# Four LSTM gates in a recurrence of 256 steps: gate sums on alternate halves of the PSUM partitions

### Which function is being tuned?

```python
x_proj = jnp.einsum('btd,gd->btg', x, W_ih) + b_ih + b_hh
def step(carry, xp):
    h, c = carry
    gates = xp + h @ W_hh.T
    i, f, g, o = jnp.split(gates, 4, axis=-1)
    c = jax.nn.sigmoid(f) * c + jax.nn.sigmoid(i) * jnp.tanh(g)
    h = jax.nn.sigmoid(o) * jnp.tanh(c)
    return ((h, c), h)
```

### What does the change do?

The sums of gates 0 and 2 stay on PSUM partitions 0 to 63, and those of gates 1 and 3 go to partitions 64 to 127, for the projections, the recurrent matmuls and ScalarE's reads. The results in SBUF stay on partitions 0 to 63. The warmers, which used banks 0, 2 and 4 in turn, now use banks 0 and 4, whose partitions 64 to 127 hold no gate. Order, count and sizes of all instructions are as before.

```diff
     def gate_bank(q, k):
         return m.bank[2 * q + k // AHEAD % 2]
 
+    def gate_rows(q):
+        return slice(q % 2 * C, (q % 2 + 1) * C)
+
     def gate_sums(q, k):
         at = k % AHEAD * B
-        return gate_bank(q, k)[0:C, at:at + B]
+        return gate_bank(q, k)[gate_rows(q), at:at + B]
...
-                nc.tensor.matmul(gate_bank(q, k)[0:C, 0:AHEAD * B], m.wi[:, q * C:(q + 1) * C], m.xseq[:, first],
+                nc.tensor.matmul(gate_bank(q, k)[gate_rows(q), 0:AHEAD * B], m.wi[:, q * C:(q + 1) * C], m.xseq[:, first],
                                  start=True, stop=False, skip_group_check=True)
...
                 for w in range(warmers):
-                    nc.tensor.matmul(m.bank[2 * (w % 3)][C:P, :], m.ones_b[:, 0:C], m.mask[:, 0:512],
+                    nc.tensor.matmul(m.bank[4 * (w % 2)][C:P, :], m.ones_b[:, 0:C], m.mask[:, 0:512],
                                      start=True, stop=True, skip_group_check=True)
```

### What does the profiler show before the change?

One profiled execution on the slowest core, in us unless ns is written; L12 is line 12 of the kernel. 1 busy time (PEld: TensorE's weight loads), 2 busy tenths in 40 slices (PEclk: granted clock), 3 DMA queues, 4 the chain that ended last, 5 costly groups with the idle time before them and its releaser, 6 DMA issues. The chain is left out here.

```text
span 1054.2 us, 18206 instructions
## 1 busy us (share of the span) xinstructions
PE 701.3 (67%) x5681; PEld 495.1 (47%) x5686; DVE 546.2 (52%) x1952; ACT 362.6 (34%) x1786; POOL 295.9 (28%) x318
## 2 busy tenths in 40 slices
PE   0051037449934888888888888884896768999900
PEld 0020035328823555555555555552575517899900
DVE  6150112157587555455554555547567864688821
ACT  0000013224534555555555555554453101333300
POOL 6773720274125000000000000000112057735665
PEclk9995569766776999999999999996896555999955
DMA  1195024312100200000000000000500000566612
GB/s 21 44 160 20 26 68 106 73 24 61 31 1 40 101 1 2 1 2 1 2 2 1 2 2 2 1 2 1 82 0 0 1 15 27 142 142 144 141 38 51
DMA packets 105242, 41.59 MB, mean 39 GB/s; under 512 B 94455, under 2 KB 100826, under 8 KB 104922
## 3 DMA queue, kind: packets, MB, share of 16 engines
q1 hardware_dynamic: 59450, 21.11, 8.7%
q0 software_dynamic: 8192, 7.37, 5.2%
q10 hardware_dynamic: 37536, 12.33, 4.7%
HBM read 20.60 MB, written 20.19 MB: 39 GB/s over the span
## 5 line engine op out<-in xcount | busy, mean ns | idle before, releaser
L1126 PE MATMUL bank<-mask,ones_b 128*64 128x512 bf16 x832 | 227.2, 386 | 0.0
L1114 PEld LDWEIGHTS bank<-ring,wh 128*64 128x64 f32 x2048 | 138.4, 137 | 167.1 <-DVE ring L1204 167.1
L1114 PE MATMUL bank<-ring,wh 128*64 128x16 f32 x2048 | 163.3, 212 | 52.9 <-DVE ring L1204 52.9
L819 POOL TENSOR_TENSOR an<-xc,rstd 128x128 f32<-128x128 f32 (+1 forms) x32 | 13.9, 442 | 472.6 <-POOLq L824 400.7
L592 ACT COPY xT<-bank 64x256 f32<-64x256 f32 x148 | 54.4, 368 | 155.2 <-PE bank L583 90.6
L1198 DVE TENSOR_TENSOR terms<-forget,cells 64x16 f32<-64x16 f32 x256 | 43.2, 169 | 101.1 <-ACT forget L1141 101.1
L1141 ACT ACTIVATE forget<-bank 64x16 f32<-64x16 f32 x256 | 45.5, 178 | 136.2 <-PE bank L1114 136.2
L1462 POOL DMA_INDIRECT rows_in<-xc,pos_i x64 | 62.5, 977 | 68.2 <-POOLq L1417 49.0
L1204 DVE TENSOR_TENSOR ring<-emit,tanc 64x16 f32<-64x16 f32 x256 | 43.0, 168 | 72.3 <-ACT tanc L1150 72.3
L1126 PEld LDWEIGHTS bank<-mask,ones_b 128*64 128x64 bf16 x832 | 70.4, 108 | 15.7 <-issue 5.5
L1150 ACT ACTIVATE tanc<-cells 64x16 f32<-64x16 f32 x256 | 55.4, 216 | 43.0 <-DVE cells L1201 43.0
(11 more groups left out here) (230 smaller groups left out, 1349.7 us busy)
## 6 DMA issues: line engine op xcount, KB each, us to landing
xb<-rows_in SPq DMA_DIRECT2D x76, 128.0 KB, 2.2
rows_out<-yb ACTq DMA_DIRECT2D x48, 128.0 KB
rows_in<-place SPq DMA_DIRECT2D x2, 1792.0 KB, 8.6
rows_in<-place ACTq DMA_DIRECT2D x4, 768.0 KB, 11.2
rows_out<-hT ACTq DMA_DIRECT2D x22, 128.0 KB, 2.6
late<-in_L_ffn_W SPq DMA_DIRECT2D x1, 2048.0 KB
late<-in_L_tok_rule_transform SPq DMA_DIRECT2D x1, 1600.0 KB, 26.8
rows_in<-xc,pos_i POOLq DMA_INDIRECT x64, 2.1
```

The lines of the kernel that those rows point to most:

```text
L1114: nc.tensor.matmul(gate_sums(q, k), m.wh[:, q * C:(q + 1) * C], m.ring[:, (k - 1) % RING, :], start=False, stop=True, skip_group_check=Tru ...
L1126: nc.tensor.matmul(m.bank[2 * (w % 3)][C:P, :], m.ones_b[:, 0:C], m.mask[:, 0:512], start=True, stop=True, skip_group_check=True)
```

### How long did it take before?

| what | value |
|---|---|
| three runs, us | 1062.98, 1073.92, 1062.79 (median 1062.98) |
| profiled execution, us | 1056.11 |
| its span, us | 1054.2 |
| TensorE busy in the span | 701.3 us (67%) |
| ScalarE busy | 362.6 us (34%) |
| VectorE busy | 546.2 us (52%) |
| granted clock, 400 to 500 us | 1.00 |

### Faster or slower?

The kernel now needs 5.4% more time.

The changed kernel takes 1122.57 us (median of four runs, 1120.15 to 1127.29), the kernel before 1063.1 us in the same comparison. The ratio is 1.0539, with a 95% interval of 1.0479 to 1.0599: 5.4% slower. The kernel before varies more than most, from 1063 to 1079 us in a later comparison, so the experiments are read by their ratios and above all by the recurrence alone, which a trace shows without the rest of the program.

The account below looks back on a forecast made before the run. The prediction took the recurrence's chain of dependent instructions, 256 steps of 1.49 us, as the bound. A gain of 0 to 5 us of 1063, likeliest a little under 3, and nothing elsewhere gave 1060.5 us, range 1052 to 1067.

Parts of the forecast that it names:

- The way to end slower that it named: Recurrence, TensorE: second gate's load delays first gate's second pass by 0.03 us a step, 8 us, 1071 us; chance 0.1.
- Weight loads beside matmuls: Recurrence, TensorE: one gate's loads run beside the previous gate's passes, a gate every 0.06 us in place of 0.115.
- ScalarE's own pace of about 0.117 us: Recurrence, ScalarE: the engine itself needs about 0.117 us between gate starts, so earlier sums for gates two and three hardly help.
- The bound on the gain: Recurrence, VectorE: product ends at 504.70, scan starts at 504.77; after 0.05 us handover at most 0.02 us a step, 5 us.
- The fourth gate off the path: Recurrence, ScalarE: the fourth gate's sigmoid starts 0.7 us ahead of its use, so it gains nothing.

### Why was the prediction wrong?

The forecast was a change within noise, 1060.5 us in a range of 1052 to 1067, and the kernel became 5.4% slower, 1122.57 us against 1063.1.

**The main cause.** ScalarE does not overlap two reads of PSUM when they take different halves of the partitions. With the gates alternating, each of its four activations starts 0.20 us after the one before, although one lasts only 0.178 us; within one half the starts are 0.117 us apart or less. The scan waits for the third gate, so two changes of half lie on each step's path: 2 x (0.205 - 0.117) = 0.175 us, times 256 steps 45 us. With the step's matmuls put back into one half and only ScalarE's reads (and the projections that feed them) alternating, the ratio to the kernel before was 1.0457; with only the step's matmuls alternating it was 0.9846; both kernels leave the recurrent part of two gates out of the result and have the changed kernel's instructions otherwise. With one change of half among the four gates it was 1.0219; with all four gates in the upper half it was 0.9962. The first to last forget sigmoid took, in these traces:

| what alternates | recurrence, us | mean step, us |
|---|---|---|
| nothing (before) | 380.3 | 1.492 |
| matmuls and reads (the change) | 433.5 | 1.700 |
| reads alone | 426.2 | 1.671 |
| one change of half in place of two | 403.8 | 1.584 |
| nothing, all in the upper half | 380.5 | 1.492 |
| matmuls alone | 371.2 | 1.456 |

**The step that failed: ScalarE's reads were taken to cost the same wherever they lie.** The prediction followed the weights and the matmuls into the other half and stopped there; that the same slice is what ScalarE reads was in the diff, but it had no term in the sum. The way to end slower that it named, a second gate's load that delays the first gate's second pass, did not happen: at full clock the first sigmoid starts 0.327 us after the first load, before and after the change.

**Weight loads beside matmuls: right.** The forecast was a gate about every 0.06 us in place of 0.115. The loads came 0.024 us apart, a gate every 0.05 us.

**ScalarE's own pace of about 0.117 us: wrong.** The prediction took this from starts that TensorE had set, and from one pair behind the tanh of the cells, 0.12 us apart, of which the first lasts 0.22 us and not 0.178. With the matmuls alone alternating ScalarE started a gate 0.06 to 0.08 us after the one before. So before the change TensorE set ScalarE's pace, and the change did remove this limit. The Trainium skill, "ScalarE: Activation LUTs", What ACT_TABLE_LOAD costs, gives an overlap of about 93 ns for back-to-back activations. With only the matmuls alternating the overlap was 0.178 - 0.080 = 0.098 us for the first pair of gates and 0.178 - 0.063 = 0.115 us for the next two, all within one half; in the changed kernel there was none (0.205 is more than 0.178): the measurement decides, and one figure for the overlap does not do for both.

**The bound on the gain: right in kind, too small.** VectorE's product of forget gate and cells was said to leave 0.02 us a step, 5 us in all. The matmuls alone brought 0.036 us a step, 371.2 against 380.3 us, 9 us. The handover from the product to the scan took 0.03 us, where the sum had put 0.05. The Trainium skill, "TensorEngine Tiling (Array Packing)", PSUM Bottleneck, warns that tiling speeds up TensorE and not the emptying of PSUM; the trace agrees as far as the gain stops at the engines behind TensorE, here at VectorE's product, and only 0.036 us of a step was won.

**The fourth gate off the path: right.** It was said to start 0.7 us ahead of its use; before the change it is 0.59 us, and in the changed kernel 0.51 us.

**The clock: a second term that was missing.** In the profiled execution of the changed kernel TensorE was granted half of its clock now and then (0.54 over 505.5 to 509 us), which stretched a step from 1.67 to between 1.77 and 2.02 us, 8 us in all. Before, the clock was 1.00 throughout the recurrence. TensorE was idle for longer before the gates of a step (up to 0.59 us, against 0.28). With one more unread matmul per step the clock was 1.00 and the mean step 1.669 us; but a kernel with the same TensorE work as the changed one, whose results merely went to other partitions, had 0.98 without it. What made the clock fall more often in the changed kernel's profiled execution stays open.

### What carries over to other kernels?

Where a matmul's output is moved to other PSUM partitions, cost its readers as well: in this kernel a small activation that reads the other half than the PSUM read before it gave up all its overlap. It started 0.20 us after that read, where within one half it was 0.117 us at TensorE's pace and 0.06 to 0.08 us at ScalarE's own. Only halves of 64 partitions were tried, with activations of 64x16 and, in the logits, 64x128, and on ScalarE alone. Keep its back-to-back reads in one half, and order them so that any change of half falls where the engine waits anyway, as between the last gate of a step and the first of the next, where the change cost nothing (0.327 us from the first load to the first sigmoid, as before). And a spacing of starts on a waiting engine tells the pace of whatever feeds it, not its own.

### What did the runs show of the hardware that was not expected?

The half seems to be remembered across an activation that reads SBUF. The bias of the logits reads partitions 0 to 63 of PSUM right behind the tanh of the cells, which reads SBUF. With all gates in the upper half it starts 0.24 us after the tanh, though both read and write partitions 0 to 63:

```profile
406.49 0.22 ACT L1153 ACTIVATE tanc<-cells 64x16 f32<-64x16 f32 x1 [0.17 <-DVE cells L1204]
406.73 0.36 ACT L1139 ACTIVATE gT<-bank,blin 64x128 f32<-64x128 f32 x1
```

With the matmuls alone alternating, where the last PSUM read was of the lower half too, it starts after 0.12 us:

```profile
410.57 0.22 ACT L1157 ACTIVATE tanc<-cells 64x16 f32<-64x16 f32 x1 [0.28 <-DVE cells L1208]
410.69 0.35 ACT L1143 ACTIVATE gT<-bank,blin 64x128 f32<-64x128 f32 x1
```

The changed kernel shows the first form and the kernel before the second (506.51 to 506.63). So in these traces the half of the last read of PSUM decides, not that of the neighbouring instruction. What in ScalarE holds the second read back, no run here shows.
